# Expanding the time step of three scan layers: five runs over two row quadrants in place of three matmuls, and 32 rows in place of 13

### What is the reference?

```python
x_dbl = jnp.einsum('kbel,ker->kblr', xs, x_proj_weight)
dt_r = x_dbl[..., :R]            # R = 6
Bs = x_dbl[..., R:R + N]         # N = 16 states
Cs = x_dbl[..., R + N:]
dt = jnp.einsum('kblr,ker->kbel', dt_r, dt_proj_weight) + dt_proj_bias[:, None, :, None]
dt = jax.nn.softplus(dt)
deltaA = jnp.exp(dt[..., None] * A[None, None, :, None, :])
deltaBx = (dt * xs)[..., None] * Bs[:, :, None, :, :]
```

### What does the change do?

The output `p_dt` of a step is now 1152 columns without gaps, which crosses two edges between PSUM banks of 512 columns. It is made by five matmuls of 384, 256, 128, 256 and 128 columns; three of them (640 columns) read rows 64 to 95 and two (512 columns) rows 96 to 127, where before two of three (768 columns) read from row 64 and one (384 columns) from row 96. All 32 rows of a quadrant are used, where 13 were; the added rows of the weight are zero. Each matmul counts the semaphore. ScalarE and VectorE read the 1152 columns. The 32 rows hold for `prepare_causal` too, whose three matmuls stay as they are.

```diff
@@ prepare @@
-        K = IMAGES * RANK + 1
+        K = QUAD
...
-        p_dt = [ph.ps(f"p_dt{b}", [P, TILES, 512]) for b in range(2)]
+        p_dt = [ph.ps(f"p_dt{b}", [P, TILES * 512]) for b in range(2)]
+        RUNS = ((0, 0, 384), (1, 512, 768), (0, 384, 512), (1, 768, 1024), (0, 1024, 1152))
...
-                    for m in range(TILES):
-                        q = DT_ROWS[m % 2]
-                        last = nc.tensor.matmul(p_dt[v % 2][:, m, 0:N], wdt[q:q + K, chunk(v // PIECES) // CHUNKS, m, :],
-                                                dtv[q:q + K, v % DTV_SLOTS, :], start=True, stop=True)
-                    last.then_inc(dt_done, 1)
+                    for side, at, end in RUNS:
+                        q, m = DT_ROWS[side], at // N
+                        cols = slice(at - m * N, end - m * N)
+                        nc.tensor.matmul(p_dt[v % 2][:, at:end], wdt[q:q + K, chunk(v // PIECES) // CHUNKS, m, :],
+                                         dtv[q:q + K, v % DTV_SLOTS, cols], start=True, stop=True).then_inc(dt_done, 1)
...
-                    a.wait_ge(dt_done, max(v - DTV_SLOTS + 1, 0) + ONE)
+                    a.wait_ge(dt_done, max(v - DTV_SLOTS + 1, 0) * len(RUNS) + ONE)
...
-                    a.wait_ge(dt_done, v + 1 + ONE)
+                    a.wait_ge(dt_done, (v + 1) * len(RUNS) + ONE)
...
-                    nc.scalar.activation(sp_b[:, v % 2], p_dt[v % 2][:, :, 0:N], ACT.Abs).then_inc(abs_done, 1)
+                    nc.scalar.activation(sp_b[:, v % 2], p_dt[v % 2][:, 0:TILES * N].rearrange("p (m n) -> p m n", m=TILES), ACT.Abs).then_inc(abs_done, 1)
...
-                    nc.vector.scalar_tensor_tensor(out=delta[:, v % SLOTS], in0=p_dt[v % 2][:, :, 0:N], scalar=0.0, in1=sp_b[:, v % 2],
+                    nc.vector.scalar_tensor_tensor(out=delta[:, v % SLOTS], in0=p_dt[v % 2][:, 0:TILES * N].rearrange("p (m n) -> p m n", m=TILES), scalar=0.0, in1=sp_b[:, v % 2],
                                                    op0=ALU.max, op1=ALU.add).then_inc(delta_ready, 1)
@@ layouts @@
-        w[f"l{l}_wdt"] = np.concatenate([w[f"l{l}_wdt"], w.pop(f"l{l}_dtb").transpose(1, 2, 0)[None]], 0)
+        spread = np.zeros((QUAD, DIRS, TILES, P), np.float32)
+        spread[:IMAGES * RANK] = w[f"l{l}_wdt"]
+        spread[IMAGES * RANK] = w.pop(f"l{l}_dtb").transpose(1, 2, 0)
+        w[f"l{l}_wdt"] = spread
```

### What did one profiled run look like?

The page is one execution under the profiler, slowest core; times in us unless marked ns, Lnnn a source line. Parts: engine busy times, 40 slices in busy tenths (PEclk is TensorE's granted clock), DMA queues, the critical chain, the costliest instruction groups (busy, mean ns, idle before and its releaser), DMA issues. The chain is left out here.

```text
span 27868.2 us, 410509 instructions
## 1 busy us (share of the span) xinstructions
PE 25132.6 (90%) x138960; PEld 9064.9 (33%) x138960; DVE 24949.7 (90%) x16019; ACT 14701.4 (53%) x19970; POOL 22624.7 (81%) x10100
## 2 busy tenths in 40 slices
PE   8999999999577999999988999999985899999996
PEld 3333333333233333333333333333332333333332
DVE  3389999999569999999986899999997799999997
ACT  1265555555267555555514655555552655555552
POOL 0179999999047999999971899999990599999992
PEclk9999999999667999999968899999997899999998
DMA  2242222221455212221266322212226612221224
GB/s 87 98 148 50 44 47 50 50 47 38 159 199 163 50 40 50 50 50 43 48 235 229 113 50 50 49 41 50 50 56 216 222 42 50 50 50 41 49 50 149
DMA packets 1121479, 2338.02 MB, mean 84 GB/s; under 512 B 98406, under 2 KB 609346, under 8 KB 1110716
## 3 DMA queue, kind: packets, MB, share of 16 engines
q1 hardware_dynamic: 1117572, 2308.66, 30.4%
q10 hardware_dynamic: 1728, 1.70, 0.0%
HBM read 1329.40 MB, written 980.58 MB: 83 GB/s over the span
## 5 line engine op out<-in xcount | busy, mean ns | idle before, releaser
L1597 POOL TENSOR_TENSOR scan_hc<-scan_bc,scan_h 128x1024 f32<-128x1024 f32 x6912 | 16073.0, 2358 | 140.3 <-PE scan_p_y L1709 79.7
L1785 DVE TENSOR_TENSOR_SCAN scan_h<-scan_da,scan_state,scan_dbu 128x1024 f32<-128x1024 f32 x6912 | 15950.5, 2332 | 37.5 <-POOL scan_dbu L1582 28.7
L1650 ACT ACTIVATE scan_da<-scan_da,scan_a_cur 128x1024 f32<-128x1024 f32 x6912 | 7521.8, 1088 | 6191.7 <-PE scan_da L1685 6191.4
L1685 PE MATMUL scan_da<-scan_dd,scan_ssel 32*128 32x512 f32 x27648 | 7867.9, 645 | 755.4 <-DVE scan_h L1785 39.2
L1685 PE MATMUL scan_p_du<-scan_dd,scan_ssel 32*128 32x512 f32 x27648 | 7905.1, 647 | 210.9 <-DMA scan_bc<-bc_d 109.0
L1772 DVE TENSOR_TENSOR scan_dbu<-scan_p_du,scan_bc 128x1024 f32<-128x1024 f32 x4752 | 5684.1, 1196 | 218.4 <-PE scan_p_du L1685 212.0
L1582 POOL TENSOR_TENSOR scan_dbu<-scan_bc,scan_dus 128x1024 f32<-128x1024 f32 x2160 | 5094.4, 2359 | 56.2 <-ACT scan_dus L1624 56.2
L1709 PE MATMUL scan_p_y<-scan_hc,scan_rsel 128*32 128x256 f32 x55296 | 4444.0, 393 | 0.0
L1693 PEld LDWEIGHTS scan_p_y<-scan_nought,scan_ssel 128*128 128x128 f32 x13824 | 2067.2, 189 | 4976.4 <-issue 3576.6
L1629 ACT ACTIVATE scan_state<-scan_h,scan_a_cur 128x1 f32<-128x1 f32 x6912 | 2036.6, 295 | 2734.4 <-DVE scan_h L1785 2609.0
L1685 PEld LDWEIGHTS scan_p_du<-scan_dd,scan_ssel 32*128 32x128 f32 x27648 | 2115.5, 185 | 4091.8 <-DVE scan_dbu L1772 3812.8
(11 more groups left out here) (225 smaller groups left out, 13758.7 us busy)
## 6 DMA issues: line engine op xcount, KB each, us to landing
scan_bc<-bc_d SPq DMA_DIRECT2D x576, 512.0 KB, 12.0
du_d<-prep_useq SPq DMA_DIRECT2D x384, 576.0 KB, 3.9
delta_d<-prep_delta SPq DMA_DIRECT2D x384, 576.0 KB, 4.4
y_d<-scan_y SPq DMA_DIRECT2D x576, 384.0 KB, 5.1
scan_dd<-delta_d SPq DMA_DIRECT2D x1136, 192.0 KB, 4.8
scan_dd<-du_d SPq DMA_DIRECT2D x1136, 192.0 KB, 6.5
fin_y<-y_d SPq DMA_DIRECT2D x288, 576.0 KB, 5.7
xs_d<-proj_xs_o SPq DMA_DIRECT2D x96, 588.0 KB, 3.3
```

What stands on the lines that cost most here:

```text
L1597: nc.gpsimd.tensor_tensor(hc[:, u % HC_SLOTS, :], c, h[:, u % H_SLOTS, :], ALU.mult).then_inc(hc_ready, 1)
L1650: nc.scalar.activation(da[u % DELTA_BANKS][:], da[u % DELTA_BANKS][:], ACT.Exp, scale=a_cur[:, slot(u)[0], u % UNITS:u % UNITS + 1]).then_ ...
L1685: return nc.tensor.matmul(dst[:, half * H:(half + 1) * H], ssel[rows, i, :], dd[rows, s, m, j, :], start=True, stop=True)
L1785: nc.vector.tensor_tensor_scan(h[:, v % H_SLOTS, :], da[v % DELTA_BANKS][:], dbu[:, v % DBU_SLOTS, :], state[:, v % UNITS:v % UNITS + 1], ...
```

### What were the times without the change?

| | |
|---|---|
| time, median of 3 | 27882.26 us (27839.51 to 27903.76) |
| the profiled execution's own time | 27869.96 us |
| its span | 27868.2 us |
| TensorE busy | 25132.6 us, 90% |
| VectorE busy | 24949.7 us, 90% |
| ScalarE busy | 14701.4 us, 53% |
| GpSimd busy | 22624.7 us, 81% |
| mean granted clock of TensorE | 0.939 |

### What was expected?

ScalarE was taken as nearly full at clock 1.00 and TensorE as the sole pace-setter at 0.50. From 27882 us, 35 us for the clock and 7 us for the shorter expansion gave 27840 us, range 27740 to 27930.

### Did it help?

New time over old: 0.9960, so close to no change.

The changed kernel takes 27773.9 us (median of 6, 27760.6 to 27778.5) beside 27875.8 us of the kernel before (median of 6, 27839.5 to 27903.8): a ratio of 0.9960, 95% interval 0.9951 to 0.9970. That is 102 us, or 0.4%, faster. The profiled execution has a span of 27774.6 us, 93.6 us under that of before.

What follows compares the result with a forecast made beforehand.

Steps and rivals of the forecast that it cites:

- What bounds the phases: Three rewritten phases: at clock 1.00 ScalarE nearly full (19.06 of 20 us), waiting 0.20 us a step; at 0.50 TensorE full.
- The price of the low clock: Three rewritten phases: about 350 us at 0.50, some 53 steps each 2.67 us longer; a steady clock would return 140 us.
- How much of it the filled rows give back: TensorE in the three phases: 32 rows for 13 may raise the clock, returning a quarter, 35 us.
- The shorter expansion: TensorE's expansion, 640 columns for 768 on the busier quadrant: 0 to 0.1 us saved or lost at 1.00; 7 us given.
- The way to the other side: Ten weight loads stretch the expansion and 0.50 lasts half as many steps again: 70 us more, 27952 us; slower 0.14.

Runs made afterwards that it cites:

- the five runs alone: Changed kernel's five matmuls with 13 rows read and in the weight, as before, against the kernel before: 27881.6 us, ratio 1.0003.

### Why was the prediction right in its direction and range, and too small?

The prediction was 27840 us with a range of 27740 to 27930; 27773.9 us were measured. The gain forecast was 42 us, and 102 us came. The forecast held a change within 0.2% the likeliest (0.51), and gave 0.35 to what came, faster by over 0.2%.

The main cause is the 32 rows. With them alone, every matmul, its length and its count as before, the kernel took 27782.2 us for 27877.9 us, 96 us less where the whole change brings 102 us; with 22 rows it took 27815.3 us, and with the five runs alone, at 13 rows, 27881.6 us. The rows act through TensorE's granted clock: in one profiled execution each, the three phases spent 391 us at 0.50 before, 206 us with the 32 rows alone, 405 us with the five runs alone, and 132 us with both. Why filled rows raise the granted clock no run here shows.

- **What bounds the phases: right.** At 1.00 ScalarE is nearly full and waits a little for TensorE; at 0.50 TensorE is full and sets the pace. The same two regimes are in the later traces: ScalarE busy 19.32 of 20 us at 1.00 in the changed kernel, TensorE 20.00 of 20 us at 0.50 with the 32 rows alone.
- **The price of the low clock: right in kind, a bit low.** It was put at 6.67 us a step against 4.0, from counts in 20 us, and 350 us at 0.50. The timeline gives 6.99 us against 4.03, and stretches cut at the first and last softplus give 391 us. What a steady clock would return was thus not 140 but about 165 us (391 x 0.42, an estimate).
- **How much of it the filled rows give back: the step that failed.** The forecast had the filled rows give back a quarter of the 140 us, 35 us, an assumption with no row behind it. The 32 rows alone returned 96 us, and 185 of 391 us left the low level, nearly a half; with the five runs it is 259 of 391 us, two thirds. That the measured time still lies in the range is owed to its width of 190 us. The sign rested on one sound reading, that TensorE was busy 20.00 us of 20 at 0.50 and still was not granted 1.00, so that time busy alone could not be what it lacked; that rows were what it lacked was a guess, and it came true.
- **The shorter expansion: mis-sized.** With the busier quadrant at 640 columns for 768 the expansion was to be a sixth, 0.24 us, shorter, but the ten weight loads in place of six were thought to eat it, leaving 0 to 0.1 us at 1.00 and twice that at 0.50. Measured were 0.20 us (1.45 to 1.25) and 0.42 us (2.85 to 2.43), close to the sixth that was named first. Spread over the loop, which passes TensorE once in two steps, this makes 0.10 us a step at 1.00, as the forecast had it. Yet at 13 rows it came to nothing in the kernel's time, as the mean clock was lower (0.937 for 0.939), and at 32 rows the 8 us that it adds are not clear of the noise. So the 7 us given for it were not confirmed.
- **The way to the other side: half right.** The ten loads were to stretch the expansion, and TensorE's shifted pattern to hold 0.50 for longer, 70 us in all. The expansion was not stretched. The longer time at 0.50 is real with the five runs at 13 rows: there layer 2 went from 445.2 to 472.9 us at a mean clock of 0.77. But the other two phases got shorter, and the kernel took 27881.6 us for 27877.9 us, not 70 us more. With 32 rows the same five runs had 132 us at 0.50 and not 405.

### What carries over to other kernels?

Where TensorE is busy all the time at clock 0.50, look at how many rows its matmuls fill before shortening them: here rows of zeros, which cost no time and compute nothing, returned 96 us. A shorter expansion is not a gain by itself where the clock swings between the two levels: the same five runs gave 4 us more at 13 rows and 8 us less at 32, neither clear of the noise, though a step is shorter at either level. Read such phases by windows of 20 us and by the step length of the loop; the mean clock of the whole kernel, 0.939 to 0.944, hides nearly all of it.

### What did the runs show of the hardware?

- The granted clock was higher where the expansion's matmuls read more rows, and rows of zeros did it: with the same three matmuls 13, 22 and 32 rows had 391, 222 and 206 us at 0.50 in the three phases, and 27876, 27815 and 27782 us for the kernel. The durations of one matmul did not change (the medians are 481 ns for 13 x 384 and for 32 x 384, and 184 ns for the loads).
- The same 32 rows changed little in `prepare_causal` (layer 1): its clock was 0.67 before, 0.67 with the 32 rows alone and 0.68 with the whole change, over 825, 825 and 823 us. Before the change TensorE idles there a third of the time (542.58 us busy of 825), and VectorE (745.13 us) and ScalarE (690.55 us) carry more of the time.
- Two row quadrants do run at once: 1152 columns of expansion hold TensorE for 1.45 us with 768 on the busier quadrant and 1.25 us with 640, while 1152 columns over all rows take 2.20 us, though the single records are nearly as long (481 and 486 ns). The Trainium skill, "TensorEngine Tiling (Array Packing)", section "Tiling Modes", lists 32-row tiles as four independent ones, and the trace agrees for the two that are used here. How much of the 0.20 us is balance and how much the layout without gaps stays open.
